# Loading the FFN weights inside the mixer's last slots, and waiting for the router constant at its first use

**Profiler page.** The page is one execution under the profiler, slowest core; times in us unless marked ns, Lnnn a source line. Parts: engine busy times, 40 slices in busy tenths (PEclk is TensorE's granted clock), DMA queues, the critical chain, the costliest instruction groups (busy, mean ns, idle before and its releaser), DMA issues. The chain is left out here.

```text
span 2746.5 us, 42314 instructions
## 1 busy us (share of the span) xinstructions
PE 2537.2 (92%) x14144; PEld 1770.3 (64%) x14144; DVE 1924.8 (70%) x3759; ACT 1452.7 (53%) x3497; POOL 392.4 (14%) x448
## 2 busy tenths in 40 slices
PE   3579999999999999999999999996989889999799
PEld 2467777777776777776777677764874534444488
DVE  5367878777787787787877887865556467676354
ACT  2265656556657566566666565643223346666311
POOL 2101111111111111110110110122220011111121
PEclk7799999999999999999999999998999989999899
DMA  2322232223223223223323223212013111110000
GB/s 91 97 59 65 66 90 67 62 69 89 64 61 97 63 68 90 59 71 88 67 65 88 67 64 84 68 26 88 0 74 124 66 47 41 36 40 25 1 12 19
DMA packets 195003, 172.68 MB, mean 63 GB/s; under 512 B 31264, under 2 KB 157296, under 8 KB 193136
## 3 DMA queue, kind: packets, MB, share of 16 engines
q1 hardware_dynamic: 189344, 168.13, 22.3%
q10 hardware_dynamic: 5456, 2.00, 0.3%
HBM read 151.70 MB, written 18.38 MB: 62 GB/s over the span
## 5 line engine op out<-in xcount | busy, mean ns | idle before, releaser
L487 PE MATMUL bank<-xh,wh 128*128 128x512 f32 x1152 | 467.4, 406 | 49.4 <-DVE wl L838 33.6
L694 ACT ACTIVATE xch<-bank,pk 128x64 f32<-128x64 f32 x1024 | 219.9, 360 | 530.0 <-PE bank L569 528.9
L617 PE MATMUL bank<-wo,yt 128*128 128x512 f32 x1024 | 452.1, 594 | 16.7 <-issue 13.8
L487 PE MATMUL bank<-xl,wh 128*128 128x512 f32 x1152 | 452.3, 393 | 0.0
L487 PE MATMUL bank<-xh,wl 128*128 128x512 f32 x1152 | 452.2, 393 | 0.0
L812 DVE SCALAR_TENSOR_TENSOR cacc<-raw,cwh,cacc 128x512 f32<-128x512 f32 x480 | 360.5, 751 | 44.4 <-ACT cacc L796 32.9
L617 PEld LDWEIGHTS bank<-wo,yt 128*128 128x128 f32 x1024 | 192.9, 190 | 238.1 <-issue 235.3
L487 PEld LDWEIGHTS bank<-xh,wh 128*128 128x128 f32 x1152 | 218.4, 190 | 97.6 <-DVE wl L838 34.4
L487 PEld LDWEIGHTS bank<-xh,wl 128*128 128x128 f32 x1152 | 218.1, 189 | 47.7
L487 PEld LDWEIGHTS bank<-xl,wh 128*128 128x128 f32 x1152 | 218.7, 190 | 40.3
L2043 ACT ACTIVATE at_PT<-bank 128x512 f32<-128x512 f32 (+3 forms) x384 | 167.4, 498 | 118.3 <-PE bank L1958 113.8
(11 more groups left out here) (246 smaller groups left out, 4637.6 us busy)
## 6 DMA issues: line engine op xcount, KB each, us to landing
xn<-w_hs_dram SPq DMA_DIRECT2D x112, 256.0 KB, 2.7
EC<-ecum_scratch SPq DMA_DIRECT2D x112, 256.0 KB, 8.6
xn<-w_gate_dram SPq DMA_DIRECT2D x80, 256.0 KB, 3.0
wo<-w_out_dram SPq DMA_DIRECT2D x8, 2048.0 KB, 9.1
rawx<-w_gate_dram SPq DMA_DIRECT2D x48, 256.0 KB, 3.1
rawx<-w_hs_dram SPq DMA_DIRECT2D x48, 256.0 KB, 2.7
qk_scratch<-at_part SPq DMA_DIRECT2D x48, 256.0 KB
at_qT<-qk_scratch SPq DMA_DIRECT2D x32, 192.0 KB, 2.6
```

The lines of the kernel that those rows point to most:

```text
L487: mm = nc.tensor.matmul(BA[bank][:, :], w[:, s, k, :], x[:, k, tok], start=(k == 0 and m == 0), stop=(k == KC - 1 and m == 2))
L617: mm = nc.tensor.matmul(BA[b][:, :], yt[:, j * P:(j + 1) * P], wo[:, j, :], start=(j == 0), stop=(j == JT - 1))
L694: o = nc.scalar.activation(xch[:, hh * HP:(hh + 1) * HP], BT[1 - u][:, i * HP:(i + 1) * HP], ACT.Copy, scale=pk[:, h, c, O_DT + hh:O_DT + ...
```

**Timings so far.**

- median of 3 executions: 2751.07 us (2749.75 to 2751.44)
- the profiled execution: 2748.32 us, span 2746.5 us
- TensorE busy: 2537.2 us (92%)
- VectorE busy: 1924.8 us (70%)
- ScalarE busy: 1452.7 us (53%)
- GpSimd busy: 392.4 us (14%)
- load of wgu, 3584 KB: 11.4 us from issue to landing
- load of wd, 1792 KB: 15.2 us from issue to landing

**Task.**

```python
x = x + mixer(layernorm(x))       # state-space mixer, 128 heads, 8 groups
x = x + ffn(layernorm(x))         # 16 experts, top 2
x = x + attention(layernorm(x))   # 32 heads, causal, with a prefix
x = x + ffn(layernorm(x))         # the same weights again

def ffn(x):
    probs = softmax(x @ gate_w.T)
    vals, idx = top_k(probs, 2);  vals = vals / sum(vals)
    w = zeros(1024, 16);  w[rows, idx] = vals
    h = silu(x @ g.T) * (x @ u.T)             # 1024 x (16*56)
    return einsum('bei,hei,be->bh', h, d, w)
```

**Modification.** The three tiles wgu, wd and wr are reserved for a moment ahead of the mixer and given back, so the mixer's tiles xh, xl, rawx, wh and wl lie over the same memory; mask is moved behind them. In the last group's slot 6, behind the request of the last decay tile EC, SyncE waits for the last projection tile and requests wr, wgu and wd. The Block that held these requests is gone. After the mixer the memory is reserved again under other names. VectorE's wait for the constant rev of the router moves from the head of the FFN to the first router step of tile 0, in both FFNs.

```diff
@@ build
-        mixer(nc, A, xr, ...)
-
-        wgu = sb(top, "wgu", [P, KC, 2, F])
-        wd = sb(top, "wd", [P, FT, C])
-        wr = sb(top, "wr", [P, KC, E])
         s_w, s_wd = sem(top, "d_ffn"), sem(top, "d_ffn_down")
-        with nc.Block() as block:
-            @block.sync
-            def _(sp):
-                sp.dma_start(wr[:, :, :], A["gate_w"]).then_inc(s_w, 16)
-                sp.dma_start(wgu[:, :, :, :], A["w_gu"]).then_inc(s_w, 16)
-                sp.dma_start(wd[:, :, :], A["w_down"]).then_inc(s_wd, 16)
+        with ExitStack() as ahead:
+            wgu = sb(ahead, "wgu", [P, KC, 2, F])
+            wd = sb(ahead, "wd", [P, FT, C])
+            wr = sb(ahead, "wr", [P, KC, E])
+        FW = (wgu, wd, wr, s_w, s_wd)
+        mixer(nc, A, FW, xr, ...)
+        sb(top, "wgu_kept", [P, KC, 2, F])
+        sb(top, "wd_kept", [P, FT, C])
+        sb(top, "wr_kept", [P, KC, E])
@@ mixer
         xl = sb(ctx, "xl", [P, KC, T], F32R)
-        mask = sb(ctx, "mask", [P, P])
         rawx = sb(ctx, "rawx", [P, KC, P])
         wh = sb(ctx, "wh", [P, WR, KC, P], F32R)
         wl = sb(ctx, "wl", [P, WR, KC, P], F32R)
+        mask = sb(ctx, "mask", [P, P])
@@ slot_loads, behind next_decay(g, z)
+                    if end and z == NT - 2:
+                        wgu, wd, wr, s_w, s_wd = FW
+                        pe_P.wait(sp, LAST_TILE)
+                        sp.dma_start(wr[:, :, :], A["gate_w"]).then_inc(s_w, 16)
+                        sp.dma_start(wgu[:, :, :, :], A["w_gu"]).then_inc(s_w, 16)
+                        sp.dma_start(wd[:, :, :], A["w_down"]).then_inc(s_wd, 16)
@@ ffn, VectorE
-                dve.wait_ge(s_rev, 1 if first_use else 2)
 ...
                     a_e.wait(dve, z + 1)
                     V = nc.vector
+                    if isinstance(z, int) and z == 0:
+                        dve.wait_ge(s_rev, 1 if first_use else 2)
                     chain(V.reciprocal(sm[:, 1:2], sm[:, 0:1]))
```

More of the change, by code:

```diff
@@ L108, in build @@
         turned = sem(top, "turned")
-        mixer(nc, A, xr, ident, identb, nhalf, stat, mv, rstd, xn, BANK, pack_dram, rows_dram, ecum_dram, skip_dram, sb, sig, sem, turned, debug)
-        wgu = sb(top, "wgu", [P, KC, 2, F])
-        wd = sb(top, "wd", [P, FT, C])
-        wr = sb(top, "wr", [P, KC, E])
         s_w, s_wd = sem(top, "d_ffn"), sem(top, "d_ffn_down")
-        with nc.Block() as block:
-            @block.sync
-            def _(sp):
-                sp.dma_start(wr[:, :, :], A["gate_w"]).then_inc(s_w, 16)
-                sp.dma_start(wgu[:, :, :, :], A["w_gu"]).then_inc(s_w, 16)
-                sp.dma_start(wd[:, :, :], A["w_down"]).then_inc(s_wd, 16)
+        with ExitStack() as ahead:
[3 more added lines that the diff above has]
+        FW = (wgu, wd, wr, s_w, s_wd)
+        mixer(nc, A, FW, xr, ident, identb, nhalf, stat, mv, rstd, xn, BANK, pack_dram, rows_dram, ecum_dram, skip_dram, sb, sig, sem, turned, debug)
+        sb(top, "wgu_kept", [P, KC, 2, F])
+        sb(top, "wd_kept", [P, FT, C])
+        sb(top, "wr_kept", [P, KC, E])
         SG = {}
-        FW = (wgu, wd, wr, s_w, s_wd)
         ffn(nc, A, FW, SG, xr, ident, nhalf, stat, mv, rstd, xn, BANK, sb, sig, sem, "f1")
@@ L145, in _, with mixer @@
                 sp.wait_ge(s, 16)
-def mixer(nc, A, xr, ident, identb, nhalf, stat, mv, rstd, xn, BANK, pack_dram, rows_dram, ecum_dram, skip_dram, sb, sig, sem, turned, debug):
+def mixer(nc, A, FW, xr, ident, identb, nhalf, stat, mv, rstd, xn, BANK, pack_dram, rows_dram, ecum_dram, skip_dram, sb, sig, sem, turned, debug):
     with ExitStack() as ctx:
```

**Forecast.** The prediction took the first FFN's opening to be bound by the load of wgu, with VectorE's own work as the new bound: 2751.07 - 11.1 - 0.4 + 0.3 = 2739.9 us, range 2737.5 to 2743.0.

**Outcome.** Change in run time: -0.38%.

The changed kernel takes 2740.34 us (median of 6, 2739.43 to 2742.38) against 2750.89 us before (median of 6, 2749.75 to 2754.42). The ratio is 0.9962 with a 95% interval from 0.9951 to 0.9973: faster by 10.6 us, by 7.4 to 13.5 us with the interval. The forecast was 2739.9 us.

A forecast was written before the change was run, and what follows sets the result against it.

The forecast's parts named there:

- the landing of the gate and up weights: First FFN's opening: ScalarE stands 21.85 us for wgu and TensorE's gate matmuls wait; early requests take this off the path.
- Size of the opening: First FFN, mixer's end to split weights: 22.79 us becomes the second FFN's 11.68, saving 11.1 us, all on the path.
- TensorE's clock: First FFN: the clock may stay low a little further in, as in the second FFN; 0.3 us lost.
- everything behind the subtraction follows at the same distance in both FFNs: After VectorE's subtraction: router step and next layer norm follow alike in both FFNs, so the whole 11.1 us counts.
- the shorter standstill: First FFN's opening: less waiting may leave TensorE's clock low further into the FFN; 0.3 us set against it.
- The moved router wait: Head of each FFN: moving VectorE's wait for the router constant gives perhaps 0.2 us per FFN, 0.4 in the sum.
- The time of landing: Mixer's end: requests behind 1851.3 us, decay tile about 9 us, weights some 16 more, there by about 1870.
- The feared slow side: Mixer's last two slots: weights delay the last decay tile and slow engines, some 15 us, 2755 us; slower: 0.02.

**Why the prediction was right, and where it was off.**

**The main cause is as forecast: the landing of the gate and up weights (wgu, 3584 KB) left the path.** Before, ScalarE stood 21.85 us and began to round wgu 12.1 us after the mixer's last addition; after, 0.36 us. What shows it is a kernel that differs from the changed one only in when it requests the weights: with the request made at the mixer's last matmuls it took 2747.5 us instead of 2740.3, and ScalarE stood 19.55 us for wgu again. The loads alone, with the router wait left at its old place, gave 2740.4 us, all of the measured gain.

**Size of the opening.** The prediction took the second FFN, which finds its weights in SBUF, as a model for the first: 11.68 us from the last addition to split weights, a gain of 11.1 us. Measured were 11.28 us. Two deviations nearly cancel. VectorE began its layer norm 1.15 us after the mixer's last addition, where in the model, the second FFN of the kernel before, it was 0.49 after attention's (2590.21):

```profile
2590.70 0.69 DVE L1466 BATCH_NORM_STATS2 stat<-xr 128x6 f32<-128x512 f32 x1 [0.48 <-POOL f_rev L1418]
...
2602.03 0.71 PE L1339 MATMUL bank<-f_wgu_hi,f_xh 128*128 128x448 f32 x1 [2.11 <-DVE f_wgu_lo L1537]
```

And its subtractions took 7.83 us instead of 8.90, since this time GpSimd's low part of the activations (f_xl, 4.53 us instead of 2.01) was held up and not VectorE's last subtraction. The gate matmuls waited for f_xl in place of the subtraction, but that cost nothing: from VectorE's layer norm to the first gate matmul it is 11.29 us here and 11.33 in the model. They started 12.44 us after the mixer's end instead of 11.82 because of the later layer norm. The gain at VectorE's next layer norm was 10.8 us.

**The mis-sized term: TensorE's clock.** The prediction put 0.3 us against a clock that stays low a little longer. In the trace it cost 1.4 us, in tile 1, where 49 matmuls took 11.28 us at a granted clock of 0.87 instead of 9.85 at 1.00. The step that failed is that everything behind the subtraction follows at the same distance in both FFNs. In the kernel before, the two FFNs are 11.1 us apart up to the layer norm of tile 1 (33.14 against 22.02 us from the last addition of the stage ahead), but only 9.5 at the last up product of tile 1 (49.40 against 39.91), because the second has a fall of the clock in tile 1 (0.61 over 4 us) and the first had none. The changed kernel's gain at that product is 9.4 us. The model had the term in it and was read too early in the stage.

The reason that was given for the low clock, the shorter standstill, is not borne out. With TensorE kept busy by filler matmuls from 1.2 us after the mixer's end until tile 0 was done, tile 0 ran at full clock and tile 1 still fell to 0.85; in the second FFN of that same trace tile 1 stayed at 1.00. What brings the fall about is open.

Open is also how much of the closeness of the forecast (2739.9 us against 2740.3) is luck. The medians differ by 10.6 us and the traces by 8.9, and there is one trace of the kernel before. If its usual execution has the fall in tile 1 and only the profiled one had none, the change costs nothing there, and 8.9 + 1.4 = 10.3 us would be near the medians' 10.6. The run with the late request points the same way, as its trace is as long as that of the kernel before (span 2746.4 against 2746.5 us) while its median is 3.0 us below. Neither proves it.

**The moved router wait.** 0.2 us per FFN was forecast; the traces show 0.23 us in the first gate matmul of the first FFN and 0.21 us in the second. Nothing of it is seen at the end of the span, and it is far below what the times can resolve.

**The time of landing.** The prediction had the weights in SBUF by about 1870 us. Its own terms (request at 1851.3, 9 us for the decay tile, 16 us for the weights) add up to 1876, and wd landed at 1878.6, 2.7 us ahead of the mixer's end. The slip was harmless here, but the margin was thinner than it said.

**The feared slow side didn't come, but one part of it came near.** The prediction's rival was that the weights would hold up the last decay tile and slow the engines, by some 15 us. The decay tile took up to 3.5 us longer to land (13.4 against 9.9 us) and still nobody waited for it; it was there some 0.4 us ahead of its reader, where before it had been 3.9 us or more. The mixer's last slot, from one addition of the output to the next, lasts 14.28 us both with the weights arriving in it and in the run that requested them late; before the change it lasted 14.11.

**The dropped Block** was left out of the sum as a term of its own. With a Block for wd alone put back, the FFN began 0.73 us later and the kernel took 2742.5 us, 2.1 us more; in the trace 0.8 us of the difference is there by the first gate matmul and the rest comes from slow matmuls in tile 1.

**What to carry to other kernels.**

Where a stage opens on a load, look for a second execution of the same stage that finds the data in place: its opening, measured from the last operation of the stage before, is the forecast for the change. Follow the two on until they run alike again, not only to the end of the opening: here the next tile differed by another 1.6 us. Read the gain at the operation that all later work waits for, not at the one that waited for the load: another producer can become the new bound in between. And to place a load ahead, add what is queued in front of it to its own time, since only the sum says how early the request must go out, and look at what is queued in front as well: here it took up to 3.5 us longer to land.

**What the runs showed of the hardware.**

- **Requests close behind each other lengthen each other.** wgu took 11.4 us from issue to landing with only the small router weights ahead of it and 21.9 us behind two decay requests, and the last decay request took 13.4 us with the weights behind it, where none took more than 9.9 before and 10.4 in the run that requested the weights late; the transfers' engines were busy for 0.13 of the 5 us around the issue, 0.47 of the next 5, and then for up to 0.96, at 413 GB/s.
- **VectorE's and GpSimd's subtractions hold each other up.** The same GpSimd subtraction f_xl took 1.28 us before and 4.53 us after, ending 1.1 us after VectorE's last subtraction (1893.71 against 1892.60); before, one of VectorE's took 3.12 us where the median is 2.02, beside f_xl. The Trainium skill, page "SBUF — State Buffer", section "Who interferes with whom", says that a VectorE instruction with two SBUF inputs contends with a GpSimd instruction that reads SBUF. The trace agrees: both have two SBUF inputs, and either one was the loser, by 1.1 us (VectorE) and 3.3 us (GpSimd). Which one loses can't be told from the starts in the trace: f_xl began 0.04 us before VectorE's last subtraction and won (1901.03 and 1901.07, before), and 1.4 us before it and lost (1889.18 and 1890.57, after).
- **The number of slow matmuls differs between traces of one kernel.** At the start of tile 0 the rows of 0.57 us are 11 in the first trace of the changed kernel and 12 in the second, 8 in the kernel before; in tile 1 they are 6 and 7 in the two traces of the changed kernel. In tile 1 of the second FFN, where the kernels without filler matmuls run the same program but for the router wait, they are 7 to 14. The Trainium skill, page "TensorE: Matmul & The Clock Gate", section "Part 1: The HAM clock gate (the "warmup" mystery)", says that the same kernel can show different counts of slow matmuls depending on the phase at its start. The counts agree. A slow matmul follows the one before it by 0.37 us and a fast one by 0.20, so seven more slow ones cost some 1.2 us, an estimate from these rows: a difference of about 1 us between two single traces need be no property of either kernel.
- **Transfers into SBUF didn't slow the engines.** With up to 413 GB/s arriving, the mixer's last slot took the 14.28 us that it took in the run that requested them late, and the slot ahead of it 15.63 us, against 15.62 before the change.
